# The scaling of a head's product with values, moved from ScalarE to VectorE, in a transformer block with product-key memory

**Profiler page.** One profiled execution on the slowest core, in us unless ns is written; L12 is line 12 of the kernel. 1 busy time (PEld: TensorE's weight loads), 2 busy tenths in 40 slices (PEclk: granted clock), 3 DMA queues, 4 the chain that ended last, 5 costly groups with the idle time before them and its releaser, 6 DMA issues.

```text
span 3194.7 us, 61961 instructions
## 1 busy us (share of the span) xinstructions
PE 2852.7 (89%) x20048; PEld 2066.6 (65%) x20304; DVE 2507.8 (78%) x9865; ACT 2230.2 (70%) x5187; POOL 2166.6 (68%) x2053
## 2 busy tenths in 40 slices
PE   5488899999988999999998889999998888999998
PEld 5356666766666666676665666666666666676666
DVE  3988888778888788888678888878777888888733
ACT  1377777777777777677677777777766776777665
POOL 0577777676667777667567777767665777776661
PEclk8699999999999899899899999989998999999898
DMA  4111111111111112111111111111111111111110
GB/s 150 42 56 57 55 47 52 51 54 51 45 48 57 53 55 57 50 44 50 44 51 54 57 55 46 52 48 56 51 39 43 56 57 53 55 48 44 41 46 15
DMA packets 80116, 166.54 MB, mean 52 GB/s; under 512 B 41713, under 2 KB 42162, under 8 KB 79282
## 3 DMA queue, kind: packets, MB, share of 16 engines
q0 software_dynamic: 65536, 134.35, 14.7%
q1 hardware_dynamic: 14258, 28.22, 2.8%
HBM read 161.38 MB, written 1.05 MB: 51 GB/s over the span
## 4 chain that ended last, share of the span: by engine, by line
PE 49%; ACT 16%; DVE 16%; POOL 9%; issue 8%; DMA 2%; SPq 0%; DVEq 0%; ACTq 0%
PE psW L410 13%; POOL G L314 9%; PE psS L329 7%; PE psM L340 6%; PE psR L351 5%; ACT G L565 5%; ACT ew L547 4%; PE psR L357 4%; DVE G L714 3%; PE psR L372 2%; DVE big L858 2%; PE psS L334 2%; DMA G<-table,idx 1%; ACT pT L640 1%; PE psM L518 1%
## 5 line engine op out<-in xcount | busy, mean ns | idle before, releaser
L314 POOL DMA_INDIRECT G<-table,idx x2048 | 2162.9, 1056 | 971.3 <-issue 627.4
L410 PE MATMUL psW<-tab,ew 128*128 128x128 f32 x8192 | 1140.1, 287 | 0.0
L410 PEld LDWEIGHTS psW<-tab,ew 128*128 128x128 f32 x8192 | 1040.3, 200 | 47.7 <-issue 47.7
L565 ACT ACTIVATE G<-G,wgt 128x128 f32<-128x128 f32 x2048 | 653.3, 397 | 74.0 <-DMA G<-table,idx 72.4
L547 ACT ACTIVATE ew<-psR 128x1024 f32<-128x1024 f32 x512 | 495.6, 1021 | 111.6 <-PE psR L358 96.6
L704 DVE SCALAR_TENSOR_TENSOR ew<-psR,ew 128x1024 f32<-128x1024 f32 x256 | 312.6, 1221 | 265.6 <-PE psR L358 156.8
L925 DVE TENSOR_REDUCE col<-psS 128x1 f32<-128x256 f32 (+7 forms) x288 | 216.8, 753 | 234.8 <-PE psS L330 232.3
L556 ACT ACTIVATE over<-psR,shift 128x1024 bf16<-128x1024 f32 x256 | 285.4, 1115 | 112.5 <-PE psR L358 96.7
L351 PE MATMUL psR<-turned,sel 64*128 64x512 bf16 x1024 | 326.9, 396 | 32.0 <-DVE ew L704 29.7
L358 PE MATMUL psR<-turned,sel 64*128 64x512 bf16 x1024 | 328.6, 402 | 0.0
L357 PE MATMUL psR<-turned,sel 64*128 64x512 bf16 x1024 | 328.4, 402 | 0.2
(11 more groups left out here) (133 smaller groups left out, 3919.8 us busy)
## 6 DMA issues: line engine op xcount, KB each, us to landing
G<-table,idx POOLq DMA_INDIRECT x2048
xin<-x SPq DMA_DIRECT2D x32, 512.0 KB
tab<-dense SPq DMA_DIRECT2D x4, 2048.0 KB, 10.5
out<-y SPq DMA_DIRECT2D x32, 32.0 KB
tab<-w_tok SPq DMA_DIRECT2D x4, 144.0 KB
iota<-iota_d SPq DMA_DIRECT2D x1, 256.0 KB
iota<-iota_d SPq DMA_DIRECT2D x1, 224.0 KB
kT<-w_pk SPq DMA_DIRECT2D x1, 128.0 KB
```

Of the source, the lines that this page charges most:

```text
L314: pool.indirect_dma_start(G[:, h % 2, k, :], None, table, bass.IndirectOffsetOnAxis(idx[:, t % 2, h, k:k + 1], 0),).then_inc(gathered[h], 16)
L410: last = pe.matmul(psW[:, 0:KV], ew[beta // 2 % EW][:, beta % 2, q * P:(q + 1) * P], tab[k][:, c, :], start=(c == 0), stop=(c == CHUNKS - 1))
L565: last = nc.scalar.mul(G[:, h % 2, k, :], G[:, h % 2, k, :], wgt[:, t % 2, h, k:k + 1])
```

**Starting point.**

| | before |
|---|---|
| median of 3 runs | 3211.31 us (3193.41 to 3220.74) |
| profiled execution, its own time | 3196.62 us |
| its span | 3194.7 us |
| TensorE matmul busy | 2852.7 us (89%) |
| VectorE busy | 2507.8 us (78%) |
| ScalarE busy | 2230.2 us (70%) |
| GpSimd busy | 2166.6 us (68%) |
| mean granted TensorE clock | 0.939 |

**Task.**

```python
def _L0_ffn_ref(x, Wq_pk, pk_keys, Wq, keys_table, values_table, Wo):
    ...
    q = (x @ Wq).reshape(b, n, HEADS, DIM) * DIM ** (-0.5)
    kv_scores, indices = _pk(x, Wq_pk, pk_keys)
    ...
    k = jnp.einsum('bnhk,bnhkd->bnhd', kv_scores, keys_table[ind])
    v = jnp.einsum('bnhk,bnhkd->bnhd', kv_scores, values_table[ind])
    sim = jnp.einsum('bihd,bjhd->bhij', q, k)
    ...
    attn = jax.nn.softmax(sim, axis=-1)
    out = jnp.einsum('bhij,bjhd->bhid', attn, v)
    out = out.transpose(0, 2, 1, 3).reshape(b, n, HEADS * DIM)
    return out @ Wo
```

**Patch.** The scaling of the product with values of heads 0 to 7 leaves ScalarE's program, where it stood first in its step. In VectorE's program it is done by `tensor_scalar` from `psM` into the same columns of `on`, in the same step, after the residual sum `Y1` and ahead of the reciprocal and of the selection. Its waits and its increment of `m_read` are the same.

```diff
@@ -574,12 +574,6 @@
             for i in range(FIRST, LAST):
-                item = ITEM.get(i - SCALED)
-                if item and item[1] != OWN:
-                    t, h = item
-                    act.wait_ge(recip_ready, NTH[item] + 1)
-                    act.wait_ge(m_full, M_USE["item", t, h] + 1)
-                    nc.scalar.mul(on[:, h * D:(h + 1) * D], psM[:, 0:D], col2[:, NTH[item] % 4, 2:3]).then_inc(m_read, 1)
                 t = tile_at(i, QUERIES + 1)
@@ -909,6 +903,13 @@
                     dve.wait_ge(m_read, M_USE["item", t, OWN] + 1)
+                item = ITEM.get(i - SCALED)
+                if item and item[1] != OWN:
+                    t, h = item
+                    dve.wait_ge(recip_ready, NTH[item] + 1)
+                    dve.wait_ge(m_full, M_USE["item", t, h] + 1)
+                    nc.vector.tensor_scalar(on[:, h * D:(h + 1) * D], psM[:, 0:D], col2[:, NTH[item] % 4, 2:3], None,
+                                            ALU.mult).then_inc(m_read, 1)
                 if i - RECIP in ITEM:
```

**After the run.** The edit cost 5.0% of the run time.

The changed kernel takes 3350.1 us (median, 3342.5 to 3368.4) against 3216.0 us. The ratio of runs on the same chip is 1.0497, with a 95% interval of 1.0441 to 1.0553: 5.0% slower, where 2.2% was forecast and the range ended at 3335 us. (The ratio is taken over runs on one chip, and so is not the quotient of the two medians, 1.042.)

A forecast was written before the change was run, and what follows sets the result against it. TensorE was taken to bound the steps, with the bank's release deciding. Sixteen tiles at 4.7 us and sixteen at 2.0 make 107 us, less 35: 3211 + 72, about 3283; predicted 3280 us, 8 in 10 between 3222 and 3335.

The forecast's parts named there:

- Release decides, not the engines' sums: All scalings: 80.0 us off ScalarE and about 60 us onto VectorE set no end; the release of the product's bank does.
- ScalarE's relief: ScalarE loses 80.0 us of scaling; less waiting behind its other work and earlier exponentials give back 35 us.
- The single releases: Seven-block tile: transposes about 3.3 us later at L421, 0.6 us at L418; one-block tile: 3.8 us at L421.
- The 0.8 us that it put on step 11: Step 11 of a tile with many blocks: 0.8 us lost behind L810, part of 4.7 us per tile.
- The sum over short tiles: Sixteen short tiles at 2.0 us each, from one release read in a one-block tile, 3.8 us late.
- a wait of 2.08 us for L704: One-block tile, at L421's delay of 3.8 us: TensorE waited 2.08 us for L704 anyway, so about 2 us stay.
- its way to the faster side: Clock rises as TensorE pauses, existing pauses absorb late releases, ScalarE's 80 us shorten the chain: 3165 us; over 1% faster: 0.09.
- What comes back: Parts of TensorE's 46.7 us waiting for the scaling behind ScalarE's other work, and earlier exponentials: 35 us taken off.

**Why the prediction had the direction and missed the size.**

**The main cause.** The scaling is what frees the one PSUM bank that TensorE writes next, and as VectorE's first instruction of a step it waits in order behind VectorE's long work of the step before. TensorE waits for the scaling 233 us instead of 29 in the profiled executions. Moving one of the eight scalings of a tile alone (head 4's, in step 21 of the tile's 32), 9.1 us of VectorE's instructions, made the kernel 2.9% slower, with 126.5 us of waiting in front of one transpose; the same VectorE work and waits without the release, 66.7 us of instructions, left the time where it was (ratio 1.0009, 0.9960 to 1.0058); and with all eight on VectorE, but that one scaling some 4 us earlier in its order, the ratio fell from 1.0497 to 1.0266. Of the 172 us between the two profiled executions 124 are TensorE's idle time; the other 48 are its own work taking longer at a lower granted clock (0.928 against 0.939), which falls right behind the same late release.

**Release decides, not the engines' sums: right.** The prediction said that the 80 us off ScalarE and some 60 us onto VectorE would not set the end. For VectorE's part this is shown by the kernel that kept the scaling and its release on ScalarE and gave VectorE the same work and waits besides (ratio 1.0009). ScalarE's relief was not tested alone.

**The single releases: right where they were looked at.** For a tile with seven blocks it read a delay of 3.3 us at step 21 and 0.6 us at step 25 from the old timeline. The new trace has 3.22 and 0.59 us. For one block it read 3.8 us; the wait is 5.14, of which 1.23 had been there before, so 3.9 are new. This works because VectorE's own times change little up to the release: when an engine will get to an instruction can be read from the old trace. The 0.8 us that it put on step 11 of each long tile, 13 us in all, was too much: 4.1 us are new there.

**The sum over short tiles: the step that failed.** The prediction counted sixteen long tiles at 4.7 us, 75 us, with steps 21, 25 and 11. For the sixteen short tiles, those with one to four blocks, it counted step 21 alone, 3.8 us each, 61 us, and let a wait of 2.08 us for L704 absorb half. The new waits are 69.5 us in the long tiles and 134.2 us in the short ones. Of the 134.2, step 21 is 64.9, as counted; the other 69.3 are the seven scalings left out, above all steps 25 (22.6 us), 11 (22.8), 3 (18.9) and 0 (12.9), less 12.7 us at steps 15 and 28, where ScalarE had been the late one. These seven alone, in short tiles alone, cost 46 us on the chip (ratio 1.0145, 1.0085 to 1.0206), against a count of nothing. The trace of one release in a one-block tile was read, and not the others. A likely reason for the difference is that a tile with one block leaves TensorE less to do and VectorE as much: from one step 21 to the next, in the kernel before, TensorE is busy 74 us and VectorE 74 of 88 us in such tiles, and 98 and 72 of 104 us in those with seven blocks.

**The clock: a term with the wrong sign.** The prediction's sum had nothing for TensorE's clock, and its way to the faster side let the clock rise as TensorE pauses. TensorE paused 124 us longer, and the clock was 0.928 to 0.939 in four runs, against 0.939 in the profiled run before; its work took 48 us longer in the profiled execution. With step 21's scaling alone late the clock was 0.924 to 0.935, and 0.78 on average in the 10 us from the waiting transpose on, where it is 0.97 in the kernel before. With that scaling back on ScalarE, or earlier on VectorE, it was 0.942 to 0.954, and 0.98 at that place. So the pauses of 3 to 5 us in front of this transpose were followed by stretches at 1.2 GHz.

**What comes back: somewhat more than counted.** The prediction let 29 us be absorbed in the wait for L704 and took off 35 for ScalarE's relief, 64 in all. By the traces 80 of the 204 us of new waiting displaced other pauses, among them 36 us that TensorE had waited for ScalarE's key copies in front of L445 and 29 of 29.7 us for L704. Its 46.7 us of waiting behind ScalarE's scaling add the weight loads' wait (25.6) to the matmuls' wait (21.1) for the same releases; by the matmul rows it was 21.1 in front of L421 and 29.0 over all.

**How far the corrected sum goes.** With the 69 us of the short tiles in it the forecast would have been 3211 + 72 + 69, about 3350, the measured median. That it meets it is partly luck: the sum still has no clock in it. For the two profiled executions, which are 172 us apart, it would give 141.

**How the releases add up.** Step 21's scaling alone costs 2.9%, the other seven alone 2.85%, all eight 5.0%. The intervals reach 0.6 to 0.9 points to either side, so the times do not show that the parts cost less together. The waits do: with step 21 on time the wait at step 25 is 63.3 us instead of 34.5, and the 117 us that leave L421 take only 82 off the waiting for all scalings. VectorE waits more, too: for the scores 382.5 us instead of 232.3 (L926, before L925, behind L330). The two engines take turns in waiting, and so an engine that is busy 76% of the time can hold back one that is busy 86%.

The Trainium skill, page "PSUM — Partial Sum Buffer", section Terms, says that TensorE and another engine must not be on one bank in the same partitions at once, so a reader has to be finished before TensorE writes any other columns there. No run here puts two engines on the bank together; the rows show the hand-over that follows from it, with transposes starting 0.06 us after the scaling's end. The same page gives 8 banks of 512 fp32 values; the kernel's PSUM tensors fill them (2048, 512, 1024 and 512 values). A bank for the products alone would be the most direct experiment. It needs room that another tensor would have to give up, and no run has it.

The Trainium skill, page "Perfetto Trace Analysis", section Optimization Strategies, advises: "When the matmul engine is idle waiting for other engines to finish their work, optimize those engines that are blocking the critical path to keep the matmul engine going." This case agrees, with 128.3 us of L421 waiting for L911, and makes it narrower: 67 us of instructions added to VectorE changed nothing, and one scaling in each tile moved some 4 us earlier in its order changed 2.3%.

**What to carry to other kernels.**

When a small operation that frees a shared buffer is moved to another engine, don't compare the two engines' sums; read at what time the new engine reaches that place in its order, and when the next writer of the buffer wants it, at every position of the schedule and in every kind of tile, the short ones too. Put such an operation where the engine comes by just as its input is complete, ahead of its long instructions and not behind them. If several releases are late, some of the waiting that is mended at one appears again at the next, so read them together. And look at the granted clock behind the pauses that a change brings: added idle time was about three quarters of the loss here (124 of 172 us).

**What the runs showed of the hardware.**

A scaling of 128x64 fp32 elements out of PSUM takes 281 ns on VectorE and 313 ns on ScalarE by the rows, and 260 ns on VectorE from SBUF. But the next VectorE instruction starts 0.20 us after its start (1582.30, 1582.50), so the rows of such short instructions overlap their neighbours and overstate what they cost the engine: the 256 from SBUF sum to 66.7 us, VectorE's busy time rose by 41 us (2549.1 against 2507.8), and the kernel took less than 0.6% more, by the upper end of the interval.

TensorE's granted clock fell behind pauses of 3 to 5 us: with the late release at step 21 it was 0.78 to 0.81 in the 10 us from the transpose on, and 0.96 to 0.98 in the six kernels without it. In the one-block tile TensorE was busy 9.28 of 10 us at clock 1.00, paused 5.14 us, and had a mean clock of 0.77 in the next 10 us.
